# One gathered tile in sixty fetched row by row through SyncE

### Which function is being tuned?

```python
h = maximum(layernorm(x), 0)
for l in range(3):
    h_in = h
    hx = h @ W_node[l]
    ef = relu(edge_attr @ W_e1[l] + b_e1[l]) @ W_e2[l] + b_e2[l]
    xi, xj = hx[dst], hx[src]                        # 400000 rows each
    att_in = concatenate([xi, xj, edge_attr], -1)
    a = sigmoid(relu(att_in @ Wa1[l] + ba1[l]) @ Wa2[l] + ba2[l])
    out = segment_sum(a * (xj + ef), dst, n) + bias[l]
    out = layer_norm(out, ln_g[l], ln_b[l])
    if l < 2: out = relu(out)
    h = out + h_in
return x + h
```

### What does the change do?

In every twelfth supertile of a layer (the last of each period of twelve; 52 periods) GpSimd gathers four tiles and leaves out the fifth. SyncE fetches that tile: at the start the byte offsets of its 128 rows are made for both halves of the table and written to DRAM; in each period SyncE has the offsets of that period in `row_at`, reads them eight at a time into registers, and issues 128 DMAs of 512 bytes from the table into the 128 partitions of `staged`, 16 of them after each of the first eight supertiles' steps. After the twelfth it waits for all the rows and for the slot to be free, and copies `staged` to the fifth tile of slot 3 by one DMA. The z_sum of that supertile waits for both. GpSimd's and SyncE's loops run over periods of twelve supertiles in place of rounds of four; the other engines' loops are unrolled so that the turn within the period is known.

```diff
@@
+        staged = sb("staged", [P, 2 * C])
+        row_at = sb("row_at", [1, P], I32)
@@ SyncE
+                def offsets(g):
+                    sp.dma_start(row_at[:, :], row_d[bass.ds(l & 1, 1), bass.ds(g, 1), :].rearrange("o g p -> (o g) p")).then_inc(s_at, 16)
+
+                def single_rows(g, n):
+                    if n == 0:
+                        sp.wait_ge(s_at, (l * (PERIODS + 1) + g) * 16 + 16)
+                        sp.wait_ge(s_tile, (l * PERIODS + g) * 16 + 16)
+                        mark(sp)
+                    for at in range(n * STEP_ROWS, (n + 1) * STEP_ROWS, LOADED):
+                        _, offs = nc.values_load_multi_w_load_instructions(
+                            row_at[0:1, at:at + LOADED], engines=[mybir.EngineType.SP], min_val=0,
+                            max_val=(2 * NPAD - 1) * ROW_BYTES,
+                            skip_runtime_bounds_check_because="the sources are nodes, as in the indices of the gathers")
+                        for j, off in enumerate(offs):
+                            sp.dma_start(staged[at + j:at + j + 1, :].bitcast(U8),
+                                         bytes_[:, bass.ds(off, ROW_BYTES)]).then_inc(s_one, 16)
+
+                def hand_over(g, s):
+                    sp.wait_ge(s_one, (l * PERIODS + g + 1) * (16 * P))
+                    sp.wait_ge(s_sc, freed(l, s, SLOTS))
+                    mark(sp)
+                    sp.dma_start(msg[SLOTS - 1][:, TILES - 1, 0:2 * C], staged[:, :]).then_inc(s_tile, 16)
-                supertiles(sp, [(0, step)])
+                offsets(0)
+                with sp.Fori(0, PERIODS) as g:
+                    for n in range(STRIDE):
+                        step(g * TURN + n // SLOTS, g * STRIDE + n, n % SLOTS)
+                        if n < P // STEP_ROWS:
+                            single_rows(g, n)
+                        if n == P // STEP_ROWS:
+                            offsets(g + 1)
+                    hand_over(g, g * STRIDE + STRIDE - 1)
+                step(ROUNDS, S - 1, 0)
@@ GpSimd
-                def gather(k, landed, at=None):
+                def gather(k, landed, at=None, tiles=TILES):
                     at = k if at is None else at
-                    for j in range(TILES):
+                    for j in range(tiles):
@@
-                def step(i, s, k):
+                def step(s, k, tiles):
                     pool.wait_ge(s_idx, l * COPIES + s + 1)
                     pool.wait_ge(s_sc, freed(l, s, SLOTS))
                     mark(pool)
-                    gather(k, s_gat[k])
-                supertiles(pool, [(0, step)])
+                    gather(k, s_gat[k], tiles=tiles)
+                with pool.Fori(0, PERIODS) as g:
+                    for n in range(STRIDE):
+                        step(g * STRIDE + n, n % SLOTS, TILES - 1 if n == STRIDE - 1 else TILES)
+                step(S - 1, 0, TILES)
@@ ScalarE, once
+            for half in range(2):
+                act.activation(row_off[:, half, :], row_src[:, :], ACT.Identity, bias=half_byte[0:PERIODS + 1, half:half + 1],
+                               scale=float(ROW_BYTES)).then_inc(s_roff, 1)
+            act.wait_ge(s_roff, 2)
+            act.dma_start(row_d.rearrange("h g p -> g h p"), row_off[:, :, :]).then_inc(s_rofd, 16)
@@ VectorE
                 def z_sum(i, s, k):
                     dve.wait_ge(s_r, done(l, s))
-                    dve.wait_ge(s_gat[k], (uses(l, i, k) + 1) * (16 * TILES))
+                    if k == SLOTS - 1:
+                        g, r = turn
+                        dve.wait_ge(s_gat[k], fetched(l, g, r))
+                        if r == TURN - 1:
+                            dve.wait_ge(s_tile, (l * PERIODS + g) * 16 + 32)
+                    else:
+                        dve.wait_ge(s_gat[k], (uses(l, i, k) + 1) * (16 * TILES))
```

More of the change, by code:

```diff
@@ L30 @@
 BF16 = mybir.dt.bfloat16
+U8 = mybir.dt.uint8
 I32 = mybir.dt.int32
@@ L57 @@
 BEYOND_STEPS = 9
+LOADED = 8
+STEP_ROWS = 16
+ROW_BYTES = 512
 def gnn_kernel(nc, x, src_t, dst_t, dst, eattr_t, w_node, w_node_t, w_e1, b_e1, w_e2, b_e2,
-               wa1, ba1, wa2, ba2, bias, ln_g, ln_b, ident, ones, window_row, part_mask, ones_bf, first_node, out):
+               wa1, ba1, wa2, ba2, bias, ln_g, ln_b, ident, ones, window_row, part_mask, ones_bf, first_node, src, out):
     N, C = x.shape
@@ L66, in gnn_kernel @@
     ROUNDS = S // SLOTS
+    PERIODS = ROUNDS * SLOTS // STRIDE
+    TURN = STRIDE // SLOTS
     T = E // P
@@ L78, in gnn_kernel @@
     assert GROUPS % 2 == 0 and BLOCKS % LB == 0 and ROUNDS * SLOTS % STRIDE == 0 and N + LATE < 1 << 15
+    assert PERIODS == LATEST + LOOPED and LATEST > 1 and STEP_ROWS % LOADED == 0 and P // STEP_ROWS < STRIDE - 1 and ROW_BYTES == 8 * C
     assert REST > 0 and WIN == 1 << WIN_BITS
@@ L109, in gnn_kernel @@
         number_d = dram("supertile_numbers", [NUMBERS, S])
+        row_d = dram("single_row_offsets", [2, PERIODS + 1, P], I32)
         acc = sb("acc", [P, ACC])
@@ L152, in gnn_kernel @@
         right = sb("right", [P, SLOTS, 2 * C], BF16)
+        staged = sb("staged", [P, 2 * C])
+        row_at = sb("row_at", [1, P], I32)
+        row_src = sb("row_src", [PERIODS + 1, P], I32)
+        row_off = sb("row_off", [PERIODS + 1, 2, P], I32)
+        half_byte = sb("half_byte", [P, 2])
         ain = msg_all[:, 0:2 * SPLIT].rearrange("p (u n) -> p u n", u=2)
@@ L257, in gnn_kernel @@
         s_lp = [sem(f"new_p_table_written{u}") for u in range(2)]
+        s_rsrc = sem("single_row_sources_landed")
+        s_roff = sem("single_row_offsets_made")
+        s_rofd = sem("single_row_offsets_written")
+        s_at = sem("single_row_offsets_landed")
+        s_one = sem("single_rows_landed")
+        s_tile = sem("single_row_tile_landed")
         s_cur = sem(
@@ L290, in mark, with fetched, rounds @@
             eng.sem_inc(s_mark, 1)
+        turn = []
+        def fetched(l, g, r):
+            own = STRIDE // SLOTS * 16 * TILES - 16
+            return l * (PERIODS * own) + g * own + (r + 1) * (16 * TILES) - (16 if r == TURN - 1 else 0)
         def supertiles(eng, stages, nodes=(), between=None):
             last = S - 1 + max((lag for lag, _ in stages), default=0)
-            def rounds(i, first):
+            def rounds(g, r, first):
+                i = g * TURN + r
                 for k in range(SLOTS):
                     for lag, body in stages:
+                        back = (k - lag) // SLOTS
+                        turn[:] = (g, r + back) if r + back >= 0 else (g - 1, r + back + TURN)
                         body(i + (k - lag) // SLOTS, i * SLOTS + (k - lag), (k - lag) % SLOTS)
-                    if first is not None:
-                        g, r = first
+                    if first:
                         for at, body in nodes:
@@ L316, in supertiles @@
                     if n >= lag:
+                        turn[:] = (0, 0)
                         body(0, n - lag, n - lag)
[L318 to L327, removed]
+            for r in range(1, TURN):
+                rounds(0, r, False)
+            with eng.Fori(1, LATEST) as g:
+                for r in range(TURN):
+                    rounds(g, r, False)
+            with eng.Fori(LATEST, LATEST + LOOPED - 1) as g:
+                for r in range(TURN):
+                    rounds(g, r, True)
+            for r in range(TURN):
+                rounds(LATEST + LOOPED - 1, r, True)
             for n in range(ROUNDS * SLOTS, last + 1):
@@ L330, in supertiles @@
                     if n - lag < S:
+                        turn[:] = divmod((n - lag) // SLOTS, TURN)
                         body((n - lag) // SLOTS, n - lag, (n - lag) % SLOTS)
@@ L477, in _ @@
             sp.dma_start(src_all[:, 0:T], src_t).then_inc(s_src, 16)
+            handed = src[0:PERIODS * STRIDE * EDGES].rearrange("(g m n) -> g m n", g=PERIODS, n=EDGES)[:, STRIDE - 1, EDGES - P:EDGES]
+            sp.dma_start(row_src[0:PERIODS, :], handed).then_inc(s_rsrc, 16)
+            sp.dma_start(row_src[PERIODS:PERIODS + 1, :], handed[0:1, :]).then_inc(s_rsrc, 16)
             sp.wait_ge(s_base_w, 32)
@@ L494, in _ @@
             sp.wait_ge(s_prep, PREP)
+            sp.wait_ge(s_rofd, 16)
+            mark(sp)
+            bytes_ = table.rearrange("n f -> (n f)").bitcast(U8).unsqueeze(0)
+            sp.sem_inc(s_tile, 16)
             with sp.Fori(0, L) as l:
@@ L497, in _ @@
                     sp.wait_ge(s_lp[u], l * TURNS[u] * 16 + 16)
+                    sp.wait_ge(s_lw[u], l * TURNS[u] * 16 + 16)
                 sp.wait_ge(s_acc, done(l, -1))
@@ L529, in step @@
                         load_right(k + n, round_rows[k + n], s_ld[k // PAIR])
-                supertiles(sp, [(0, step)])
+                def offsets(g):
[16 more added lines that the diff above has]
+                    sp.wait_ge(s_sc, freed(l, s, SLOTS))
+                    mark(sp)
```

(13 more changed lines are left out.)

### Where does the old version spend its time?

The page is one execution under the profiler, slowest core; times in us unless marked ns, Lnnn a source line. Parts: engine busy times, 40 slices in busy tenths (PEclk is TensorE's granted clock), DMA queues, the critical chain, the costliest instruction groups (busy, mean ns, idle before and its releaser), DMA issues.

```text
span 12015.7 us, 167369 instructions
## 1 busy us (share of the span) xinstructions
PE 5925.5 (49%) x29601; PEld 5281.6 (44%) x29602; DVE 4947.1 (41%) x15465; ACT 2372.5 (20%) x6491; POOL 8981.8 (75%) x9460
## 2 busy tenths in 40 slices
PE   4455555555555445555555555544444444444444
PEld 4444444444444444444444444444444444444444
DVE  5344444444444334444444444443344434334334
ACT  2122222222222112222222222211111111111111
POOL 5777777777777677777777777767777777777777
DMA  5222222222222222222222222222222222222222
GB/s 165 78 81 81 81 81 81 81 81 81 80 80 80 76 78 81 81 81 80 80 80 81 80 80 81 80 76 78 79 79 79 79 79 79 79 79 79 79 79 73
DMA packets 783783, 981.13 MB, mean 82 GB/s; under 512 B 464824, under 2 KB 524346, under 8 KB 783353
## 3 DMA queue, kind: packets, MB, share of 16 engines
q0 software_dynamic: 300000, 615.00, 18.3%
q10 hardware_dynamic: 248583, 315.43, 8.4%
q1 hardware_dynamic: 235152, 50.25, 2.1%
HBM read 928.45 MB, written 51.36 MB: 82 GB/s over the span
## 4 chain that ended last, share of the span: by engine, by line
POOL 41%; issue 40%; DMA 8%; PE 4%; DVE 3%; POOLq 1%; DVEq 1%; ACT 1%; SPq 0%; ACTq 0%
POOL msg_all L597 41%; DMA msg_all<-gather_table,idx 8%; PE out_ps L862 4%; DVE ahot L1116 1%; ACT idx L701 1%; DVEq L1125 1%; DVE hot L1097 1%; POOLq L320 0%; POOLq L617 0%; DVE logit L1111 0%; POOLq L616 0%; SPq L460 0%; DVE zw L1105 0%; DVEq L1097 0%; PE zr_ps L842 0%
## 5 line engine op out<-in xcount | busy, mean ns | idle before, releaser
L597 POOL DMA_INDIRECT msg_all<-gather_table,idx x9375 | 8905.1, 950 | 2908.4 <-issue 2776.5
L862 PE MATMUL out_ps<-ahot,msg_all 128*128 128x32 f32 x18750 | 4386.5, 403 | 5523.5 <-DVE ahot L1116 5500.5
L862 PEld LDWEIGHTS out_ps<-ahot,msg_all 128*128 128x128 f32 x18750 | 4139.1, 329 | 6016.9 <-DVE ahot L1116 3369.3
L1092 DVE TENSOR_TENSOR z<-zr_ps,msg_all 128x320 f32<-128x320 f32 x1875 | 922.1, 492 | 6186.7 <-DMA msg_all<-gather_table,idx 6160.8
L747 ACT ACTIVATE msg_all<-zr_ps 128x320 f32<-128x320 f32 x1875 | 819.9, 437 | 3915.3 <-PE zr_ps L855 3914.0
L855 PE MATMUL zr_ps<-right,left_ring 117*128 117x128 bf16 x9375 | 1335.4, 308 | 418.6 <-DVE left_ring L1087 404.2
L752 ACT ACTIVATE a<-logit,cur 128x5 f32<-128x5 f32 x1875 | 561.0, 299 | 4870.7 <-DVE logit L1111 4070.0
L855 PEld LDWEIGHTS zr_ps<-right,left_ring 117*128 117x128 bf16 x9375 | 1095.6, 157 | 510.3 <-issue 472.9
L1105 DVE SCALAR_TENSOR_TENSOR zw<-z,cur 128x320 f32<-128x320 f32 x1875 | 909.7, 485 | 0.0
L1111 DVE TENSOR_REDUCE logit<-zw 128x5 f32<-128x320 f32 x1875 | 901.2, 481 | 0.1
L1087 DVE TENSOR_SCALAR left_ring<-rel_ring,pidx 96x640 bf16<-96x640 int16 x1875 | 836.8, 446 | 42.0 <-DMA right<-p_table 23.2
(11 more groups left out here) (116 smaller groups left out, 1305.6 us busy)
## 6 DMA issues: line engine op xcount, KB each, us to landing
rel_ring<-dst_minus_base ACTq DMA_DIRECT2D x936, 240.0 KB
msg_all<-gather_table,idx POOLq DMA_INDIRECT x9375
right<-p_table SPq DMA_DIRECT2D x1875, 12.0 KB
left_ring<-attr_parts ACTq DMA_DIRECT2D x936, 22.5 KB
left_ring<-attr_parts ACTq DMA_DIRECT2D x939, 7.5 KB
left_ring<-attr_parts ACTq DMA_DIRECT2D x936, 15.0 KB
gather_table<-tabs ACTq DMA_DIRECT2D x98, 128.0 KB, 1.9
p_table<-pparts ACTq DMA_DIRECT2D x98, 96.0 KB, 2.0
```

The source lines that it names most:

```text
L597: pool.indirect_dma_start(out=msg[k][:, j, 0:2 * C], out_offset=None, in_=table, in_offset=bass.IndirectOffsetOnAxis(ap=idx[:, at, j:j + 1 ...
L862: t = pe.matmul(out_ps[:, par, 0:WIN], msg[k][:, j, C:3 * C], ahot[:, par, j, :], start=(j == 0), stop=(j == TILES - 1))
L1092: dve.tensor_tensor(z[:, :, :], z_part(k % 2), msg[k][:, :, 0:C], ALU.add).then_inc(s_zsum, 1)
```

### What were the times without the change?

| what | value |
|---|---|
| time, median of 3 runs (lowest to highest) | 12038.21 us (12035.7 to 12038.89) |
| the profiled execution's own time: its span | 12015.7 us |
| GpSimd (POOL) busy | 8981.8 us, 75% |
| TensorE (PE) busy | 5925.5 us, 49% |
| VectorE (DVE) busy | 4947.1 us, 41% |
| ScalarE (ACT) busy | 2372.5 us, 20% |
| the gathers' DMA queue, share of 16 engines | 18.3% |
| the queue with the loads of `right` among its transfers (q1) | 2.1% |

### What was expected?

The prediction took GpSimd's gathers to bound the kernel through all three layers. It took off 197 us for 156 gathers and gave back 15 us for setup and late tiles: 11856 us, range 11830 to 12060.

### Did it help?

Slower: a run takes 6.4% more time than it did.

The changed kernel takes 12805.85 us (median of 4 runs, 12805.42 to 12806.46) against 12036.99 us for the kernel before: a ratio of 1.0638, 95% interval 1.0623 to 1.0653. It is slower by 769 us, where 182 us less were forecast. The profiled execution spans 12804.6 us.

The account below looks back on a forecast made before the run.

Parts of the forecast that it names:

- The worth of 156 gathers of 1.26 us taken off GpSimd, 197 us.: On GpSimd, one gather of sixty goes, 52 a layer; all 197 us lie on the path if SyncE delivers in time.
- A row at 0.35 to 0.45 us of SyncE, 45 to 58 us a period.: In SyncE's queue, 128 row loads more a period, each 0.35 to 0.45 us with its register work.
- All of SyncE's work at some 55 to 68 us.: SyncE's rows, loads of right, offset reads and two small transfers take 55 to 68 us of a 74 us period.
- SyncE falls back by several us in the eight supertiles with rows, which the early loads absorb.: In supertiles with rows SyncE loses several us, absorbed by early loads of right; it stays behind GpSimd as the bound.
- The hand-over of the tile needs slot 3 free, which lies earlier than GpSimd's own turn there, so the copy lands beside the four gathers.: At SyncE's copy into slot 3, the slot frees before GpSimd's turn, so the copy runs beside four gathers; no separate size.
- 15 us for setup and late tiles: Over the whole kernel, the 15 us given back against the 197 us taken off.
- The strongest way to the other side: Rows at 0.6 us make SyncE the bound, about 82 us a period, near 13100 us; slower by over 0.2% had chance 0.19.

### Why was the prediction wrong?

The main cause: SyncE, the engine that was given the rows, stood still for 7.5 us in every one of 156 periods (1168.7 us in all) because its own late loads held up what it waited for; that made its period 80.2 us, where GpSimd's 59 gathers need 73.8 us. At 6.4 us a period that is some 1000 us, and the kernel lies 967 us above what the gathers taken off alone would have given (12036.99 us less the 198.3 us measured for them below). Two runs show the cause. With the same 128 rows spread evenly over the period, so that rows fill that stand, the kernel went from 6.4% slower to 1.5% faster (ratio 0.9853 to the kernel before). With the rows packed as they were, but the copy of the fetched tile moved to ScalarE's queue and two staging buffers in turn, so that SyncE need not stand, the ratio was 0.9889.

- *The worth of 156 gathers of 1.26 us taken off GpSimd, 197 us.* Right. With the 128 row transfers of a period replaced by one transfer, and the copy and its wait kept, the kernel took 198.3 us less than before (ratio 0.9834).
- *A row at 0.35 to 0.45 us of SyncE, 45 to 58 us a period.* Right: eight rows and their read take 3.45 us, 0.43 us a row, 55.2 us for 128.
- *All of SyncE's work at some 55 to 68 us.* Too low. Its own work is 72.7 us (80.2 less the stand of 7.5). The term that was mis-sized is what is not rows: some 17.5 us, where the sum left about 10, and these 10 were to hold the reads of the offsets, which are already in the 55.2. Each of the two reads of window bases inside the period left a gap of 2.0 us ahead of its loads. From the copy to the first load of the next period passed 5.55 us: some 2.7 us of it from the loop's branch to the next instruction, 2 us for another such read. This alone did not make the kernel slower, as the two runs above show, but it left SyncE only 1 us below GpSimd's 73.8.
- *SyncE falls back by several us in the eight supertiles with rows, which the early loads absorb.* It fell back 14 us: eight supertiles took it 64.2 us (5037.13 to 5101.31), where GpSimd needs 50, and VectorE's wait for these loads rose from 23.2 us to 5357.5 us. That the loads can absorb so much is shown by the packed rows with two staging buffers: SyncE took 66.4 us for eight supertiles, and that wait was 698.4 us. In the changed kernel the stand of 7.5 us came on top.
- *The hand-over of the tile needs slot 3 free, which lies earlier than GpSimd's own turn there, so the copy lands beside the four gathers.* This is the step that failed. It asked when the tile comes, and not what SyncE does meanwhile; the stand is in no term of the sum, which gave back only 15 us for setup and late tiles. SyncE works through its program in order: while it waited 7.5 us for the slot, the loads of `right` and the rows of the next period waited too. And the slot was late because the load of `right` for supertiles 8 and 9 had been issued behind 128 rows; from it to the free slot passed 10.4 us. So SyncE waited for the effect of its own delay, once in every period.
- *The strongest way to the other side* was put as rows of 0.6 us, which would make SyncE the bound at 82 us a period and about 13100 us. (128 such rows are 76.8 us; with the 10 us that the sum left for the rest that is 87, not 82.) SyncE did become the bound at 80.2 us, but with rows of 0.43 us: the rest was the stand and the underrated reads. That 82 and 80.2 lie near each other is luck.

Moving the copy off SyncE was not enough by itself. With the copy on ScalarE's queue and one staging buffer the kernel stayed at ratio 1.0627: SyncE then stood 1125.9 us, ahead of the next period's first row, for the copy to empty the buffer. The copy came later still, behind an activation for the same supertile, so this run does not show what one buffer and an earlier copy would give.

### What carries over to other kernels?

An engine that issues transfers for others in one program order needs two numbers: the sum of its issues over a period, and each wait in that order with what the wait depends on. If a wait depends on a load that the same engine issues late, the stand adds to the sum; here a sum of 72.7 us fitted a period of 73.8, and a stand of 7.5 us turned a gain of 1.5% into a loss of 6.4%. Spread such extra work evenly, so that work stands between the late load and the wait for its effect, or give the wait a second buffer; moving the waiting instruction to another queue did not help here while one buffer tied both ends.

### What did the runs show of the hardware that was not expected?

- A row transfer of 512 bytes occupies SyncE's queue for 228 ns (median), and the next follows 0.32 us after its start; a load of 96 rows, 12 KB, takes 317 ns. With 24 times the bytes it occupies the queue 1.4 times as long.
- Reading eight offsets into registers takes 781 ns (median; 527 at least), four window bases 477 ns (466 at least). At 16 reads a period the first are 12.5 us, nearly a quarter of the 55.2 us of rows and reads. The Trainium skill, page "DMA: Bandwidth & Descriptors", section "Latency and other measured facts", names a floor of about 600 ns for such a read; both minima of this trace lie under it, and the measurement decides. In the kernel before, the same read of four window bases took 299 ns (282 at least); why it is slower in the changed kernel is open.
- A turn of SyncE's loop costs more in the changed kernel: from the end of the branch to the next instruction pass 2.7 us (median), where it was 0.12 us in the kernel before and 0.23 us with the 128 rows replaced by one transfer. The branch itself takes 53 ns. The long gap goes with the rows written out in the loop's body; its cause is not shown.
- A stand can lie in the span of a semaphore instruction or in none. At the copy in the changed kernel the marker spans 7349 ns; with the copy on ScalarE's queue SyncE stood 8.2 us at a time ahead of the first row (1125.9 us, 137 times), and the marker there spans 17 ns (at 5081.8).
- 19968 extra transfers of 512 bytes did not slow GpSimd's gathers by themselves: with the rows spread over the period a gather took 956 ns on average, and 955 ns with the rows replaced by one transfer a period (950 in the kernel before, 960 in the changed one; the median is 944 ns in all four).
